# Mixture-of-experts kernel: GpSimd issues each tile's scatter ahead of a later tile's gather

## The chip, the cores and the metric

The kernel runs on one core of a Trainium2 chip. A time is device microseconds of one execution, and the median of several executions is compared. A profiled execution gives the trace from which the rows below are read.

## The reference, cut to what matters

A batch of 16 blocks of 128 tokens with 256 features each goes through a dense layer with a low-rank adapter that is chosen per block. The result h goes through a mixture of experts: of 32 experts, each token takes the four with the highest score, with softmax weights that are scaled to sum to one. Beside the large experts there are 16 small ones, each shared by two large ones. The result is added to x.

```python
def _routing(x2d, gate_w):
    logits = x2d @ gate_w.T
    rw = jax.nn.softmax(logits, axis=-1)
    scores = jax.nn.sigmoid(logits)
    _, sel = jax.lax.top_k(scores, TOP_K)          # 4 of 32
    w = jnp.take_along_axis(rw, sel, axis=-1)
    return w / w.sum(axis=-1, keepdims=True), sel

def _moe(x2d, Wg, Wu, Wd, cw):
    g = jnp.einsum('th,ehi->eti', x2d, Wg)
    u = jnp.einsum('th,ehi->eti', x2d, Wu)
    a = jax.nn.silu(g) * u * cw.T[:, :, None]
    return jnp.einsum('eti,eih->th', a, Wd)

h = cond(x, W, A, Bm, scalings, adapter_idx)       # dense layer and low-rank adapter
large = _moe(h, Wg, Wu, Wd, cw_large)              # 32 experts, 96 wide
small = _moe(h, cWg, cWu, cWd, cw_small)           # 16 experts, 128 wide, sel // 2
out = x + large + 0.05 * small
```

## The kernel before

The kernel has three stages. In the first, four groups of four blocks are loaded, the dense layer and the adapter are computed, the rows h are written to a DRAM tensor (`h_rows`), and the routing is worked out: which token goes to which row of which tile. A tile is 128 rows that all go to one expert; 95 tiles (`TILES`) are enough for any routing. Two tables say for each tile which token each row has (`gather_table`) and where its result goes (`scatter_table`).

The second stage, the expert stage, runs over the 95 tiles. It is written out by hand for each engine, with semaphores between them; TensorE, ScalarE and VectorE go in passes of four tiles (`UNROLL`), most of them in a loop, while GpSimd's 95 steps are written out one after the other. For a tile t:

- GpSimd gathers its 128 rows of h into one of four buffers of `h_tile` by an indirect DMA (line 371).
- TensorE transposes them (line 920) into PSUM, which counts up `tileT_ready`; VectorE and ScalarE copy and split the transposed rows (lines 721, 452 and 713).
- TensorE multiplies with the up weights of the large and the small expert (lines 935 and 947), ScalarE applies silu (line 460), VectorE multiplies (line 729), TensorE transposes the hidden rows (lines 955 and 956), VectorE copies them (lines 737 and 738).
- TensorE multiplies with the down weights (lines 965 and 967). ScalarE copies the result into one of four buffers of `h_sb` (line 468), which counts up `down_copied`.
- GpSimd scatters that buffer to the rows of `y_rows` in DRAM by an indirect DMA (line 377).

TensorE works ahead of itself. In its pass over tile t its queue holds, in this order: the first half of the up matmuls of tile t+1, the transposes of the hidden rows of tile t, the transposes of the rows of tile t+2, the second half of the up matmuls of tile t+1, and the down matmuls of tile t. The transposes of tile t+2 wait for its gather:

```python
transpose_hidden(t, j)
if ahead(j, last, before_last):
    transpose_tile(*at(i, j, 2))
if upper:
    up(1, t + 1, j + 1, coming).then_inc(up_ready, 1)
down(t, j, experts[j], first=first and j < 2)
```

At the head of each pass of four tiles TensorE's sequencer reads the numbers of the next experts from a table. Beside the first eight tiles VectorE also computes the routing weights (lines 758 to 787).

The four buffers of `h_tile` are free again for tile t+4 when tile t has been transposed; ScalarE writes a buffer of `h_sb` again when the scatter of four tiles ago has landed. GpSimd issues the first four gathers ahead of its loop over the tiles. In the loop before the change, a step first waits for the transposes of tile t and issues the gather of tile t+4, then waits for ScalarE's copy of the results of tile t and issues its scatter.

In the third stage, when all scatters have landed, SyncE loads the rows of `y_rows` back, VectorE adds them up with their weights (line 800), and the result is stored.

Of the kernel before, what the change touches and what calls it, by code (L numbers as in the profile page):

```python
# [36 lines left out]
def moe_kernel(nc, x_blocks, x_rows, adapter_index, cond_w, cond_a, cond_b, scalings, gate,  # L37
               large_up, small_up, large_down, small_down, cond_rank, out):
    GROUPS, _, KC, _ = x_blocks.shape
    BLOCKS = GROUPS * UNROLL  # L40
    D = KC * P
# [40 lines left out]
    with ExitStack() as ctx:  # L82
# [3 lines left out]
        def sem(name):  # L86
            return ctx.enter_context(nc.semaphore(name))
# [164 lines left out]
        down_copied = sem("down_copied")  # L252
# [80 lines left out]
        @block.gpsimd  # L333
        def _(pool):
            pool.iota(part_index[:, :], [[1, 1]], base=0, channel_multiplier=1,
                      allow_small_or_imprecise_dtypes=True).then_inc(iotas_made, 1)
            pool.iota(iota_row[:, :], [[1, P]], base=0, channel_multiplier=0,
                      allow_small_or_imprecise_dtypes=True).then_inc(iotas_made, 1)
            pool.iota(iota_half[:, :], [[1, P]], base=0, channel_multiplier=0,
                      allow_small_or_imprecise_dtypes=True).then_inc(iotas_made, 1)  # L340

            pool.iota(token_value[:, :], [[P, BLOCKS]], base=1, channel_multiplier=1,
                      allow_small_or_imprecise_dtypes=True).then_inc(iotas_made, 1)
            pool.iota(expert_key[:, :], [[KEY_STEP, EXPERTS]], base=KEY_STEP, channel_multiplier=0,
                      allow_small_or_imprecise_dtypes=True).then_inc(iotas_made, 1)

            pool.iota(empty_value[:, :], [[0, COLUMNS // SPARE], [P, SPARE]], base=TOP_K * TOKENS + 1,
                      channel_multiplier=1, allow_small_or_imprecise_dtypes=True).then_inc(iotas_made, 1)
            pool.memset(ones[:, :], 1.0).then_inc(constants_made, 1)
            pool.memset(zeros[:, :], 0.0).then_inc(constants_made, 1)  # L350

            pool.memset(reset_e[:, :, 1:EXPERTS], 1.0).then_inc(constants_made, 1)
            pool.memset(reset_e[:, :, 0:1], 0.0).then_inc(constants_made, 1)
            pool.memset(reset_b[:, :, 1:UNROLL], 1.0).then_inc(constants_made, 1)
            pool.memset(reset_b[:, :, 0:1], 0.0).then_inc(constants_made, 1)
            pool.memset(chosen_before[:, 0, :], 0.0).then_inc(constants_made, 1)
            pool.memset(score[:, :, EXPERTS:], FILLER).then_inc(constants_made, 1)
            pool.memset(wanted[:, :, TOP_K:], FILLER).then_inc(constants_made, 1)

            pool.wait_ge(iotas_made, 6)
            for b in range(BLOCKS):
                pool.wait_ge(rows_placed, b // UNROLL + 1)
                for k in range(TOP_K - POOL_HOTS, TOP_K):
                    ins = pool.tensor_scalar(row_hot[:, b, k, :], iota_half[:, :], slot_row[:, b, k:k + 1],  # L366
                                             token_value[:, b:b + 1], ALU.is_equal, ALU.mult)
                ins.then_inc(pool_row_hots, 1)

            def gather(t):  # L370
                pool.indirect_dma_start(  # L371
                    h_tile[:, t % UNROLL, :], None, h_dram[:, :],
                    bass.IndirectOffsetOnAxis(gather_table[:, t:t + 1].bitcast(U32), 0))\
                    .then_inc(gathered[t % UNROLL], 16)

            def scatter(t):
                pool.indirect_dma_start(  # L377
                    y_dram[:, :], bass.IndirectOffsetOnAxis(scatter_table[:, t:t + 1].bitcast(U32), 0),
                    y_sb[:, t % UNROLL, :], None).then_inc(scattered[t % UNROLL], 16)


            for c in range(POOL_SPLITS):
                pool.wait_ge(w_high_made, c + 1)
                pool.tensor_tensor(w_low[:, c], w_small_up[:, c], w_high[:, c].bitcast(F32), ALU.subtract)\
                    .then_inc(low_by_pool, 1)


            pool.wait_ge(tables_written, 1)
            for j in range(UNROLL):
                pool.wait_ge(h_stored[j], 16 * GROUPS)  # L390
            for t in range(UNROLL):
                gather(t)

            for t in range(TILES):
                if t + UNROLL < TILES:

                    pool.wait_ge(tileT_ready, t + 1)
                    gather(t + UNROLL)

                pool.wait_ge(down_copied, t + 1)  # L400
                scatter(t)

        @block.scalar
        def _(act):
# [402 lines left out]
        def _(pe):  # L807
# [116 lines left out]
            def load_experts(i):  # L924

                _, experts = nc.values_load_multi_w_load_instructions(
                    expert_table[0:1, bass.ds(i, 1), 0:UNROLL + 1].rearrange("p o u -> p (o u)"), engines=[PE_ENGINE],
                    min_val=0, max_val=EXPERTS - 1, skip_runtime_bounds_check_because="the table is clamped to it")
                return [(e, e // 2) for e in experts]
# [128 lines left out]
```

## Time and profile before

| | |
|---|---|
| median of three runs | 417.43 us (413.9 to 417.94) |
| profiled execution, its time | 415.45 us |
| its span, first to last instruction | 413.6 us |
| mean granted clock of TensorE | 0.897 |
| TensorE busy | 319.8 us (77% of the span) |
| VectorE busy | 246.9 us (60%) |
| GpSimd busy | 238.3 us (58%) |
| ScalarE busy | 127.6 us (31%) |

A time is compared with a time and a span with a span; 1.9 us of the profiled execution lie around its span. Busy shares are means over stages with different limits: TensorE's 77% holds a first stage with long waits and a third one in which it does nothing. Times in the rows are microseconds from the start of the span; PE is TensorE, PEld its weight loads, DVE VectorE, ACT ScalarE, POOL GpSimd.

### The profile page before, as it was taken

How to read it: one execution, taken by the hardware profiler on the slowest of the kernel's cores; microseconds unless marked ns; L12 is line 12 of the kernel's file. 1: busy time of each engine (PE TensorE's matmuls, PEld its weight loads, DVE VectorE, ACT ScalarE, POOL GpSimd, SP SyncE). 2: the span in 40 equal slices, each digit the busy share in tenths (PEclk: the TensorE clock that was granted, in tenths of full speed). 3: DMA queues.
4: the chain of work that ended last, by engine and by line, in shares of the span. 5: the costliest groups of instructions: out<-in, count | busy, mean ns of one | idle time of the engine just before them, and what ended most of it. 6: DMA issues, size and time to landing. Idle time of an engine off the chain costs nothing.

```text
span 413.6 us, 7785 instructions
## 1 busy us (share of the span) xinstructions
PE 319.8 (77%) x1951; PEld 276.5 (67%) x1952; DVE 246.9 (60%) x777; ACT 127.6 (31%) x337; POOL 238.3 (58%) x263
## 2 busy tenths in 40 slices
PE   3999824609979999999999999999999999990000
PEld 1555422308868888888889888898888988980000
DVE  2166779995786555555555555555555555542997
ACT  1313232334333333343343333333334333330000
POOL 2018999933656666667666666676766666640000
PEclk9999855558999999999999999999999999996555
DMA  8999795001224444232222232233222222216993
GB/s 288 227 283 337 255 338 257 0 26 53 90 76 152 126 138 130 89 97 93 89 89 89 89 94 86 88 101 101 89 89 89 94 90 95 90 65 195 359 381 106
DMA packets 30795, 58.12 MB, mean 140 GB/s; under 512 B 5152, under 2 KB 21792, under 8 KB 30560
## 3 DMA queue, kind: packets, MB, share of 16 engines
q1 hardware_dynamic: 21664, 33.08, 24.8%
q0 software_dynamic: 9120, 24.92, 18.8%
q8 instruction: 4, 0.07, 0.1%
q14 instruction: 7, 0.06, 0.0%
HBM read 41.33 MB, written 16.65 MB: 140 GB/s over the span
## 4 chain that ended last, share of the span: by engine, by line
PE 66%; DVE 19%; issue 6%; DMA 5%; SPq 2%; ACT 1%; POOL 1%; DVEq 0%; POOLq 0%; ACTq 0%
PE bank L935 16%; PE bank L947 16%; PE bank L965 10%; PE bank L967 10%; DVE x_sb L800 7%; PE bank L920 5%; PE bank L955 2%; PE bank L956 2%; DMA h_rows<-h_sb 2%; PE bank L907 1%; PE bank L818 1%; DVE tile_hot L651 1%; DMA y_back<-y_rows 1%; PE bank L830 1%; DVE score L548 1%
## 5 line engine op out<-in xcount | busy, mean ns | idle before, releaser
L377 POOL DMA_INDIRECT y_rows<-h_sb,scatter_table x95 | 94.2, 992 | 69.8 <-ACT h_sb L468 66.4
L371 POOL DMA_INDIRECT h_tile<-h_rows,gather_table x95 | 92.5, 973 | 35.3 <-issue 22.8
L935 PE MATMUL bank<-w_large_up,tileT 128*128 x380 | 95.8, 334 | 10.4 <-issue 10.2
L452 ACT ACTIVATE tileT_high<-tileT 128x256 fp32r<-128x256 f32 x95 | 39.6, 417 | 140.6 <-DVE tileT L721 140.6
L947 PE MATMUL bank<-w_high,tileT_high 128*128 x190 | 79.6, 419 | 0.0
L935 PEld LDWEIGHTS bank<-w_large_up,tileT 128*128 128x128 f32 x380 | 63.0, 191 | 23.1 <-issue 19.1
L737 DVE COPY hiddenT<-bank 96x128 f32<-96x128 f32 x95 | 27.3, 287 | 74.3 <-PE bank L956 74.1
L713 DVE TENSOR_TENSOR tileT_low<-tileT,tileT_high 128x256 fp32r<-128x256 f32 x95 | 40.4, 425 | 45.9 <-ACT tileT_high L452 45.9
L965 PE MATMUL bank<-w_large_down,hiddenT 96*128 x190 | 58.9, 391 | 4.6 <-DVE hiddenT L738 4.6
L366 POOL TENSOR_SCALAR row_hot<-iota_half,slot_row,token_value 128x128 f16<-128x128 f16 x48 | 40.9, 863 | 30.1 <-DVE slot_row L600 30.1
L967 PE MATMUL bank<-w_small_down,hiddenT 128*128 x190 | 56.6, 378 | 0.0
L947 PE MATMUL bank<-w_low,tileT_high 128*128 x190 | 53.8, 283 | 0.0
L468 ACT ACTIVATE h_sb<-bank 128x256 f32<-128x256 f32 x95 | 36.4, 384 | 38.3 <-PE bank L967 38.3
L920 PE MATMUL bank<-identity,h_tile 128*128 128x128 f32 x190 | 36.9, 276 | 10.7 <-DMA h_tile<-h_rows,gather_table 10.7
L967 PEld LDWEIGHTS bank<-w_small_down,hiddenT 128*128 128x128 f32 x190 | 36.0, 189 | 5.2
L721 DVE COPY tileT<-bank 128x256 f32<-128x256 f32 x95 | 39.0, 410 | 0.0
L947 PE MATMUL bank<-w_high,tileT_low 128*128 x190 | 37.7, 280 | 0.0
L729 DVE TENSOR_TENSOR hidden<-silu_g,bank 128x224 f32<-128x224 f32 x95 | 36.1, 380 | 2.0 <-ACT silu_g L460 2.0
L947 PEld LDWEIGHTS bank<-w_low,tileT_high 128*128 128x128 f32 x190 | 36.4, 192 | 0.0
L947 PEld LDWEIGHTS bank<-w_high,tileT_high 128*128 128x128 f32 x190 | 36.3, 191 | 0.0
L800 DVE SCALAR_TENSOR_TENSOR x_sb<-y_back,route_weight,x_sb 128x256 f32<-128x256 f32 x64 | 29.7, 484 | 10.5 <-DMA y_back<-y_rows 8.7
L965 PEld LDWEIGHTS bank<-w_large_down,hiddenT 96*128 96x128 f32 x190 | 28.9, 189 | 6.4 <-issue 5.8
(132 smaller groups left out, 404.4 us busy)
## 6 DMA issues: line engine op xcount, KB each, us to landing
y_back<-y_rows SPq DMA_DIRECT2D x16, 512.0 KB, 7.2
w_large_up<-large_up SPq DMA_DIRECT2D x16, 384.0 KB, 6.2
w_small_up<-small_up SPq DMA_DIRECT2D x1, 4096.0 KB, 14.9
w_large_down<-large_down SPq DMA_DIRECT2D x1, 3072.0 KB, 20.5
xT<-x_blocks SPq DMA_DIRECT2D x4, 512.0 KB, 5.0
w_small_down<-small_down SPq DMA_DIRECT2D x16, 128.0 KB, 6.0
h_rows<-h_sb SPq DMA_DIRECT2D x16, 128.0 KB, 5.6
x_sb<-x_rows SPq DMA_DIRECT2D x16, 128.0 KB, 2.3
```

The source lines that it names most:

```text
L366: ins = pool.tensor_scalar(row_hot[:, b, k, :], iota_half[:, :], slot_row[:, b, k:k + 1], token_value[:, b:b + 1], ALU.is_equal, ALU.mult)
L371: pool.indirect_dma_start(h_tile[:, t % UNROLL, :], None, h_dram[:, :], bass.IndirectOffsetOnAxis(gather_table[:, t:t + 1].bitcast(U32), 0))\
L377: pool.indirect_dma_start(y_dram[:, :], bass.IndirectOffsetOnAxis(scatter_table[:, t:t + 1].bitcast(U32), 0), y_sb[:, t % UNROLL, :], None ...
L452: nc.scalar.activation(tileT_high[:, j % 2, :, :], tileT[:, j % 2, :, :], ACT.Copy)\
L713: dve.tensor_tensor(tileT_low[:, j % 2, :, :], tileT[:, j % 2, :, :], tileT_high[:, j % 2, :, :].bitcast(F32), ALU.subtract).then_inc(low_ ...
L721: dve.tensor_copy(tileT[:, j % 2, :, :], bank[j % 2][:, 0:D].rearrange("p (c t) -> p c t", c=KC))\
L800: ins = dve.scalar_tensor_tensor(x_sb[:, b, :], y_back[:, j, k, :], route_weight[:, k, b:b + 1], x_sb[:, b, :], ALU.mult, ALU.add)
L920: last = pe.transpose(bank[j % 2][:, c * P:(c + 1) * P], h_tile[:, j, c * P:(c + 1) * P], identity[:, :])
L935: pe.matmul(halves[:, :, 0:INTER], tileT[:, j % 2, c, :], w_large_up[:, bass.ds(e, 1), c, :].rearrange("p o (h i) -> p (o h) i", h=2), sta ...
L947: last = pe.matmul(halves[:, :, INTER:HID], rows[:, j % 2, part, :], w[:, bass.ds(chunk, 1), part, :].rearrange("p o (h i) -> p (o h) i", ...
L965: pe.matmul(bank[6 + j % 2][:, 0:D], hiddenT[0:INTER, j % 2, 0, :], w_large_down[:, bass.ds(e, 1), :].rearrange("p o d -> p (o d)"), start ...
L967: pe.matmul(bank[6 + j % 2][:, 0:D], hiddenT[:, j % 2, 1, :], w_small_down[:, bass.ds(chunk, 1), :].rearrange("p o d -> p (o d)"), start=F ...
```

## The change

Within a step of GpSimd's loop the two halves change places. The scatter of tile t is issued first, after its wait; then comes the wait for the transposes of tile t and the gather of tile t+4. The four gathers ahead of the loop, the number of instructions, all buffers and all other engines stay as they are.

```diff
             for t in range(TILES):
+                pool.wait_ge(down_copied, t + 1)
+                scatter(t)
                 if t + UNROLL < TILES:
 
                     pool.wait_ge(tileT_ready, t + 1)
                     gather(t + UNROLL)
-
-                pool.wait_ge(down_copied, t + 1)
-                scatter(t)
```

## Rows read from the trace of the kernel before

**Rows 1.** The page: busy tenths of TensorE and its granted clock, in 40 slices.

```profile
PE   3999824609979999999999999999999999990000
PEclk9999855558999999999999999999999999996555
```

**Rows 2.** The page: the chain that ended last, by line.

```profile
PE bank L935 16%; PE bank L947 16%; PE bank L965 10%; PE bank L967 10%; DVE x_sb L800 7%; PE bank L920 5%; PE bank L955 2%; PE bank L956 2%; DMA h_rows<-h_sb 2%; PE bank L907 1%; PE bank L818 1%; DVE tile_hot L651 1%; DMA y_back<-y_rows 1%; PE bank L830 1%; DVE score L548 1%
```

**Rows 3.** Waits from 140 to 360 us: us in total, times, longest us.

```profile
POOL y_rows L377 <- ACT h_sb L468: 43.9, 71, 1.6
...
PE bank L935 <- issue: 8.9, 18, 0.7
```

**Rows 4.** Instructions on `h_tile`, 140 to 360 us: the gathers, and issue to landing.

```profile
L371 POOL DMA_INDIRECT h_tile<-h_rows,gather_table x77: 970/970/974, 141.4 to 359.3; - x77
...
DMA to landing us min/median/max: 2.6/2.8/2.8
```

**Rows 5.** Line 377, the scatters: who waited for them (an empty list).

```profile
L377 POOL DMA_INDIRECT y_rows<-h_sb,scatter_table x95: 969/987/1234, 100.5 to 373.3; - x95
...
who waited for it (us, times):
busy tenths in 40 slices 0000000001323333323323333332333333330000
```

**Rows 6.** The chain that ended last, 89 to 97 us: start, us, what.

```profile
90.61 2.89 DMA h_tile<-h_rows,gather_table
...
93.55 0.69 PE bank L920 x2
94.23 0.65 PE bank L935 x2
```

**Rows 7.** Timeline, 250 to 262 us: start, us, engine, line; idle before and releaser.

```profile
253.14 0.97 POOL L371 DMA_INDIRECT h_tile<-h_rows,gather_table  x1 [0.30 <-PE bank L920]
...
255.28 0.38 PE L920 MATMUL bank<-identity,h_tile 128*128 128x128 f32 x2
...
255.44 0.99 POOL L377 DMA_INDIRECT y_rows<-h_sb,scatter_table  x1 [1.33 <-ACT h_sb L468]
...
256.73 0.60 PE L967 MATMUL bank<-w_small_down,hiddenT 128*128 x2
256.73 0.97 POOL L371 DMA_INDIRECT h_tile<-h_rows,gather_table  x1 [0.30 <-issue]
...
257.36 0.38 ACT L468 ACTIVATE h_sb<-bank 128x256 f32<-128x256 f32 x1 [0.37 <-PE bank L967]
...
257.94 0.38 PE L920 MATMUL bank<-identity,h_tile 128*128 128x128 f32 x2
...
258.02 0.99 POOL L377 DMA_INDIRECT y_rows<-h_sb,scatter_table  x1 [0.32 <-ACT h_sb L468]
```

**Rows 8.** GpSimd's timeline: the scatters of tiles 0, 3, 8, 54 and 92.

```profile
100.53 1.00 POOL L377 DMA_INDIRECT y_rows<-h_sb,scatter_table  x1 [5.14 <-ACT h_sb L468]
...
108.53 1.00 POOL L377 DMA_INDIRECT y_rows<-h_sb,scatter_table  x1 [0.39 <-ACT h_sb L468]
...
128.35 0.99 POOL L377 DMA_INDIRECT y_rows<-h_sb,scatter_table  x1 [2.38 <-ACT h_sb L468]
...
262.16 1.23 POOL L377 DMA_INDIRECT y_rows<-h_sb,scatter_table  x1 [1.88 <-issue]
...
368.64 0.97 POOL L377 DMA_INDIRECT y_rows<-h_sb,scatter_table  x1 [1.68 <-ACT h_sb L468]
```

**Rows 9.** Windows: length, busy time of each engine, PEclk, DMA share, GB/s.

```profile
114.00:125.00 11.00, 8.59 (x52) 7.54 (x53) 9.27 (x24) 3.14 (x9) 6.00 (x7) 1.00 0.23 72
```

**Rows 10.** The chain that ended last, 140 to 165 us.

```profile
142.96 0.33 PE bank L935 x2
```

**Rows 11.** TensorE's timeline: a pair of down matmuls behind a wait, one without.

```profile
115.07 0.69 PE L965 MATMUL bank<-w_large_down,hiddenT 96*128 x2 [1.37 <-DVE hiddenT L738]
...
129.20 0.59 PE L965 MATMUL bank<-w_large_down,hiddenT 96*128 x2
```

## Prediction

> **What bounds the kernel now.** The page comes first: TensorE is busy in nine tenths or more of nearly every slice of the expert stage, at the full granted clock, and below that before it and after it [rows 1]. The chain that ended last confirms it: its largest shares are matmul lines of that stage [rows 2]. So the stage between the first scatter and the last one is set by TensorE, and what matters is what can make TensorE wait there.
>
> Next come the waits, taken for the middle of that stage (140 to 360 us). The only idle time of TensorE that the list shows is 8.9 us of "issue" in 18 places, the reading of the next four experts at the head of each pass of the loop. No wait of TensorE for a gather is in the list, while GpSimd itself waited 43.9 us for ScalarE's copies of the results [rows 3]. A gather lands 2.8 us after its instruction starts (2.6 to 2.8 in this stretch), of which 0.97 us are the instruction [rows 4]. The scatter has nobody waiting for it: the list under that heading is empty [rows 5].
>
> What a late gather does is to be seen at the start of the stage: the gather of tile 1 was issued at 90.61, took 2.89 us to land, and the transposes of TensorE began at 93.55, 0.05 us after it landed [rows 6]. So TensorE follows a gather's landing at once.
>
> **How far ahead the gathers run.** Number the scatters S0 to S94 and the gathers G0 to G94 by tile. Before, GpSimd's order is G4, S0, G5, S1, G6 and so on. The condition on G(t+4), that tile t has been transposed, was met two tiles earlier, so G(t+5) goes out right behind S(t). TensorE transposes tile t+2 during its pass over tile t, so G(t+5) is needed in the pass over tile t+3: **three tiles after the scatter that it stands behind.** The timeline shows one step [rows 7]: S52 starts at 255.44 and G57 behind it at 256.73. The gather one step earlier, G56 at 253.14, lands about 253.14 + 2.80 = 255.94 and is used at 257.94, in the pass over tile 54: 2.00 us to spare.
>
> **The change, part by part.** Nothing is added or removed; one gather per tile moves behind one wait and one scatter. Three things follow.
>
> *The scatter goes first.* S(t) no longer has a gather ahead of it. Nobody waits for a scatter but ScalarE four tiles on and the final loads [rows 5], and the last four scatters have no gather ahead of them in either version. Gain: 0.
>
> *The wait for the transpose* now stands behind the scatter. It was met long before, and the instruction issues as now, 1.29 us after its scatter starts (256.73 − 255.44) [rows 7]. Cost: 0; what covers it is the two-tile lead of the transposes.
>
> *The gather moves by a whole tile.* G56 now stands behind S52 in place of S51. If S52 stayed where it is, G56 would start at 256.73 and land at 259.53, where TensorE wants it at 257.94: 1.59 us late. This doesn't happen once. S(t) waits for ScalarE's copy of tile t, that for the down matmuls of tile t, and these stand in TensorE's queue behind the transposes of tile t+2, which wait for G(t+2). After the change G(t+2) stands behind S(t−2). So **a loop closes over two tiles**: scatter, gather, transposes, down matmuls, copy, scatter. It can't be faster than the sum of its links. Before, the same loop closed over three tiles, and TensorE hid it.
>
> The links, by rows 7 except where another group is named:
> - scatter's start to gather's start: 1.29 us (255.44 to 256.73)
> - gather's start to landing: 2.80 us, the median; 2.6 to 2.89 at the ends [rows 4, 6]
> - landing to TensorE's start: 0.05 us [rows 6]
> - TensorE starting again after a wait: the trace has no wait for a gather at this clock. The nearest rows: a pair of down matmuls takes 0.69 us behind a wait and 0.59 without one [rows 11]. Bounds 0, if the stall hides the start, and 0.2, if both pairs of the stretch pay it; I take one such step, 0.10.
> - transposes' start to the next scatter's start: 255.28 to 258.02 = 2.74 us. In it the down matmuls end at 256.73 + 0.60 = 257.33, ScalarE copies from 257.36 for 0.38, and 0.28 us later the scatter starts. No other wait hides in this link: the copy of the hidden rows, which before follows close on TensorE, gets the stall to finish in.
>
> Sum 1.29 + 2.80 + 0.05 + 0.10 + 2.74 = **6.98 us for two tiles, 3.49 a tile.** TensorE alone needs 2.66 for a plain tile (255.28 to 257.94) and 3.59 where a pass of the loop begins (253.14 to 256.73, read from the gathers), so at most 6.25 for two; the 0.93 us at the head of a pass lies inside the stall. GpSimd alone needs no more than 2.58 a tile (255.44 to 258.02, with hardly a wait in it), 5.16 for two. The gather loop is the longest of the three, so it binds.
>
> For the landing the trace shows 2.8 us [rows 4]. The Trainium skill, page "DMA: Bandwidth & Descriptors", section "Anatomy of one DMA — SWDGE (gpsimd) path", gives about 2.0 us plus the bytes over 436 GB/s, which for 128 KB is an estimate of 2.3 us; with it in place of 2.80 the pair would take 6.48 and the kernel about 451 us. The trace doesn't agree, and its 2.8 is used.
>
> *From S0 to the end.* S0 starts at 100.53 and S8 at 128.35 [rows 8]; between them VectorE also computes the routing weights, which stretches the tiles. By the gather loop alone S8 can't come before 100.53 + 4 × 6.98 = 128.45. If the stretch from S3 to S8 keeps its 19.82 us (108.53 to 128.35) behind an S3 at 100.53 + 6.98 + 2.66 = 110.17, S8 comes at 129.99. I take 130.0, as VectorE's work is of the same length; it is 1.65 later than now. From S8 to S92 are 84 tiles: now 368.64 − 128.35 = 240.29 us, 2.861 a tile; then 42 × 6.98 = 293.2, so +52.9. S93 and S94 wait for no gather that is late, and the tail behind them is as it is.
>
> One more: GpSimd once stood 1.88 us without a cause that the profile shows, ahead of S54 at 262.16 [rows 8]. Before, the two microseconds to spare took it up. Now such a stop lies in the loop: 4.14 us between S53 and S54 (258.02 to 262.16) in place of 2.66, +1.5. Bounds 0 (it falls on the half of a pair that has room) and 1.5; I take 1.5.
>
> **Sum:** 1.65 + 52.9 + 1.5 = +56.0 us. The profiled execution took 415.45 us (span 413.6), so 471.5; the median of the runs is 417.43, 2 us higher. I say 472, 13% slower.
>
> **The rivals.**
>
> *TensorE's clock falls.* TensorE would be busy for about 5.32 of 6.98 us, 76%, with a stall of some 1.6 us in every pair. For the clock holding: from 114 to 125 us TensorE was busy 8.59 of 11 us, 78%, with stalls for VectorE, and the granted clock stayed 1.00, its level of 2.4 GHz [rows 9]. Against: early in the kernel it stood at the other level, 1.2 GHz, while TensorE was partly idle [rows 1]. If it falls, a pair of up matmuls takes 0.65 us [rows 6] in place of 0.33 [rows 10], so a tile 2.66 × 1.97 + 0.23 = 5.47 us and TensorE binds, without stalls; full activity then brings the clock back, as it did in the tenth slice, from 93 us [rows 1]. With half the 84 tiles at each level: 84 × (4.48 − 2.861) = +136, and with the other terms about 554 us. The Trainium skill, page "TensorE: Matmul & The Clock Gate", section "A second HAM failure mode: psum-queue depth-cycling", tells of a kernel whose short, frequent idle gaps made the clock swing between its two levels, which speaks for this rival; the stretch of 114 to 125 us, with a gap of 1.37 us [rows 11], does not agree with it. Chance 5%.
>
> *The lead is enough, or is lost only once: not slower.* Four buffers could let the gathers run ahead again after the first late one, and then the price is 1.6 us once: 417 us. It decides at a pair's loop of 2 × 2.861 = 5.72 us: the five links would have to be 1.26 us shorter, the gather landing in 1.54 us. Nothing in the trace lands so fast (2.6 is the least), and the order in the queue lets no gather pass its scatter. Chance 4%: 3 for no change, 1 for a gain.
>
> *The gather lands sooner when TensorE is stalled*, since less else is read then: the least seen, 2.6, gives 42 × 0.2 = 8.4 us less, 463; half a microsecond less than the median, 2.3, gives 21 less, 451. Below 459 with 5%.
>
> **How the numbers follow.** The forecast, the loop over two tiles at about 7 us, has 86%. Its bounds: landing 2.6 to 2.89 gives −8.4 to +3.8; starting again 0 to 0.2 gives ±4.2; the start of the stage −1.5; the stop −1.5; the median over the profiled time +2. All the low ones together give 456, all the high ones 482; the low corner needs every bound at once, and a second stop of GpSimd would add 1.5. The range is 459 to 484. It leaves out the clock, the sooner landing and the case of no change. A difference under 1%, about 4 us, is what this kernel's measurement can't tell from none. Slower by over 1%: 0.96; within: 0.03; faster: 0.01.
>
> **What would show it.** In the changed kernel's waits TensorE's transposes wait for the gather some 45 times, 1.2 to 1.8 us each, where before no such wait is in the stage. Scatters come in pairs, about 2.7 and 4.3 us apart, 7.0 from the first of a pair to the next; GpSimd's gather starts 1.29 us behind its scatter; ScalarE's and VectorE's times stay; the granted clock in the stage stays 1.00; the tail behind S94 has its old length. The prediction is wrong if a pair takes under 5.8 us, if the landing is far from 2.8, or if the clock in the stage is below 1.

## The result, and the profile after

The changed kernel takes 469.8 us in the median of four runs (468.46 to 470.39), the kernel before 416.3 us on the same occasion. The ratio is 1.129, with a 95% interval of 1.122 to 1.136: 53.5 us more. The profiled execution took 470.39 us with a span of 468.6 us, 55.0 us more than the span before.

The page of the changed kernel, beside [rows 1] and [rows 2]: busy tenths of TensorE, its granted clock, and the chain that ended last by line. Line numbers behind the change are one lower than before.

```profile
PE   4989427188888888888888788788788779774000
...
PEclk9989655579999999999999999999999999998555
...
DMA h_tile<-h_rows,gather_table 26%; POOL y_rows L377 9%; DVE x_sb L799 6%; PE bank L946 5%; PE bank L966 4%; PE bank L964 4%; PE bank L919 4%; PE bank L934 4%; ACT h_sb L467 4%; DMA h_rows<-h_sb 2%; PE bank L829 2%; PE bank L817 2%; DVE tile_hot L650 1%; PE bank L906 1%; DMA y_back<-y_rows 1%
```

The nines of TensorE in the expert stage have become eights and sevens, while the clock is as high as it was. The chain, which was a row of matmul lines, now begins with the gather's transfer, and the scatter comes second.

The waits from 140 to 420 us, beside [rows 3], and the landing of the gathers in that stretch, beside [rows 4]:

```profile
POOL y_rows L377 <- ACT h_sb L467: 97.0, 80, 2.2
...
PEld bank L919 <- DMA h_tile<-h_rows,gather_table: 53.4, 52, 1.7
PE bank L919 <- DMA h_tile<-h_rows,gather_table: 40.9, 47, 1.5
```

```profile
DMA to landing us min/median/max: 2.6/2.8/3.0
```

The second and third line had no counterpart before: TensorE (third line) waits for the gather 47 times in 81 tiles. The gather itself is no slower, 2.8 us in the median as before. It is only asked for later.

One turn of the chain that ended last in the changed kernel (start, us, what), beside the links that were read from [rows 6, 7]:

```profile
256.88 0.99 POOL y_rows L377
257.87 0.30 issue
258.17 2.76 DMA h_tile<-h_rows,gather_table
260.93 0.04 issue
260.98 0.44 PE bank L919 x2
...
262.65 0.45 PE bank L966 x2
263.10 0.02 issue
263.12 0.39 ACT h_sb L467
263.51 0.27 issue
263.78 0.99 POOL y_rows L377
```

This is the loop, from scatter to scatter in 263.78 − 256.88 = 6.90 us, with nothing between its links. The matmul lines that are left out lie between the transposes and the last down matmuls.

GpSimd's scatters of the changed kernel, beside [rows 8]: those of tiles 0, 8, 42, 43, 44, 92 and 94.

```profile
101.86 1.00 POOL L377 DMA_INDIRECT y_rows<-h_sb,scatter_table  x1 [6.79 <-ACT h_sb L467]
...
131.30 0.99 POOL L377 DMA_INDIRECT y_rows<-h_sb,scatter_table  x1 [2.22 <-ACT h_sb L467]
...
249.84 0.99 POOL L377 DMA_INDIRECT y_rows<-h_sb,scatter_table  x1 [2.08 <-ACT h_sb L467]
...
252.51 0.99 POOL L377 DMA_INDIRECT y_rows<-h_sb,scatter_table  x1 [0.41 <-ACT h_sb L467]
...
256.88 0.99 POOL L377 DMA_INDIRECT y_rows<-h_sb,scatter_table  x1 [2.10 <-ACT h_sb L467]
...
423.65 0.99 POOL L377 DMA_INDIRECT y_rows<-h_sb,scatter_table  x1 [3.26 <-ACT h_sb L467]
...
428.30 0.97 POOL L377 DMA_INDIRECT y_rows<-h_sb,scatter_table  x1 [1.12 <-ACT h_sb L467]
```

From S8 to S92 are 423.65 − 131.30 = 292.35 us for 42 pairs of tiles: 6.96 us a pair, 3.48 a tile, where it was 2.86. That stretch alone is 52.06 us longer than before. Here the scatters come in pairs, 2.67 and 4.37 us apart: the first of a pair lets TensorE run on, the second waits for the loop to come round.

The windows view of the changed kernel (length, busy time of each engine with its count, PEclk, DMA share, GB/s), beside [rows 9]:

```profile
140.00:420.00 280.00, 231.77 (x1450) 202.87 (x1449) 128.97 (x404) 86.16 (x243) 158.12 (x162) 1.00 0.25 80
```

TensorE is counted busy for 83% of that stretch and its granted clock is 1.00 in the mean: none of the loss there is clock.

### The profile page after: what moved, and what is told of

The parts are those of the page before. It is cut to its first block, busy times and chain, and to the rows that moved or that the text cites. A ratio compares the mean times of both kernels' runs of the same rounds, so it can differ in the third digit from the quotient of the medians.

```text
span 468.6 us, 7785 instructions
## 1 busy us (share of the span) xinstructions
PE 332.2 (71%) x1951; PEld 274.4 (59%) x1952; DVE 252.7 (54%) x777; ACT 129.6 (28%) x337; POOL 238.2 (51%) x263
## 4 chain that ended last, share of the span: by engine, by line
DMA 30%; PE 28%; DVE 17%; POOL 10%; issue 9%; ACT 4%; SPq 1%; DVEq 0%; ACTq 0%; POOLq 0%
DMA h_tile<-h_rows,gather_table 26%; POOL y_rows L377 9%; DVE x_sb L799 6%; PE bank L946 5%; PE bank L966 4%; PE bank L964 4%; PE bank L919 4%; PE bank L934 4%; ACT h_sb L467 4%; DMA h_rows<-h_sb 2%; PE bank L829 2%; PE bank L817 2%; DVE tile_hot L650 1%; PE bank L906 1%; DMA y_back<-y_rows 1%
## 5 line engine op out<-in xcount | busy, mean ns | idle before, releaser
L919 PE MATMUL bank<-identity,h_tile 128*128 128x128 f32 x190 | 40.7, 296 | 57.8 <-DMA h_tile<-h_rows,gather_table 57.6
L919 PEld LDWEIGHTS bank<-identity,h_tile 128*128 128x128 f32 x190 | 20.5, 143 | 73.6 <-DMA h_tile<-h_rows,gather_table 62.7
L964 PE MATMUL bank<-w_large_down,hiddenT 96*128 x190 | 57.1, 381 | 2.7 <-DVE hiddenT L737 2.7
L946 PEld LDWEIGHTS bank<-w_low,tileT_high 128*128 128x128 f32 x190 | 36.5, 192 | 0.0
L946 PEld LDWEIGHTS bank<-w_high,tileT_high 128*128 128x128 f32 x190 | 36.5, 192 | 0.0
```

The costliest lines, as they stand in the source:

```text
L919: last = pe.transpose(bank[j % 2][:, c * P:(c + 1) * P], h_tile[:, j, c * P:(c + 1) * P], identity[:, :])
L946: last = pe.matmul(halves[:, :, INTER:HID], rows[:, j % 2, part, :], w[:, bass.ds(chunk, 1), part, :].rearrange("p o (h i) -> p (o h) i", ...
L964: pe.matmul(bank[6 + j % 2][:, 0:D], hiddenT[0:INTER, j % 2, 0, :], w_large_down[:, bass.ds(e, 1), :].rearrange("p o d -> p (o d)"), start ...
```

## Experiments

The theory: the time of a tile is the larger of TensorE's own 2.86 us and the gather loop's 6.96 us over the number of tiles between the scatter that a gather stands behind and the pass that transposes it. The rival: every gather that is issued a tile later costs a price of its own, 53.5 us over 91 tiles or 0.59 us each. Each run is compared with the kernel before on the same occasion. The first table gives what each measured; the column "S8 to S92" is read from the scatters of its profiled run.

| run | median us | ratio to before, 95% interval | S8 to S92, us |
|---|---|---|---|
| kernel before | 415.3 to 416.3 | | 240.29 |
| changed kernel | 469.8 | 1.129 (1.122 to 1.136) | 292.35 |
| e1, loop over one tile | 929.8 (one run) | | 719.14 |
| e2, swap in even tiles | 470.7 | 1.132 (1.125 to 1.140) | 293.21 |
| e3, swap in the first of four | 452.3 | 1.087 (1.080 to 1.094) | 275.40 |
| e4, swap in the third of four | 432.6 | 1.042 (1.035 to 1.049) | 257.63 |
| e5, loop over four tiles | 416.1 | 1.002 (0.999 to 1.005) | 240.38 |
| e6, wait first, then gather | 419.3 | 1.010 (1.004 to 1.017) | 243.06 |
| e7, changed, copy in quarters | 484.8 | 1.162 (1.153 to 1.171) | 306.88 |
| e8, before, copy in quarters | 411.3 | 0.989 (0.984 to 0.995) | 236.48 |
| e9, before, scatter later | 413.8 | 0.998 (0.996 to 1.000) | 239.06 |
| e10, before, copy later | 410.5 | 0.989 (0.987 to 0.991) | 235.79 |

### e1: the gather one tile later again

```diff
-                if t + UNROLL < TILES:
-                    pool.wait_ge(tileT_ready, t + 1)
-                    gather(t + UNROLL)
+                if 1 <= t and t + UNROLL - 1 < TILES:
+                    pool.wait_ge(tileT_ready, t)
+                    gather(t + UNROLL - 1)
```

> The gather of tile t+4 stands behind the scatter of tile t+1, one tile later again than in the changed kernel. Theory (a loop over the links scatter, gather, transposes, down matmuls, copy, 6.96 us long, closed over as many tiles as lie between the scatter and the transposes): the loop closes over one tile, so 6.96 us a tile; with S1 at about 104 us, 91 tiles to S92 and 47 us behind it, 104 + 633 + 47 = 784 us if the granted clock stays 1.00. TensorE would be busy under 40% of the time; if its clock falls to the lower level, the 1.7 us of matmuls in the loop double and a tile takes 8.6 us, 930 us in all. Rival (each gather that is issued a tile later costs the same 0.59 us a tile as the first step did, 53.5 us over 91 tiles): 523 us.

Measured 929.8 us: the loop over one tile, and with the clock fallen part of the time. The windows view of this run, and one turn of its chain:

```profile
140.00:800.00 660.00, 374.16 (x1386) 327.95 (x1386) 136.14 (x393) 89.24 (x231) 150.54 (x154) 0.69 0.11 34
```

```profile
403.77 0.97 POOL y_rows L377
404.74 0.30 issue
405.05 2.75 DMA h_tile<-h_rows,gather_table
...
407.84 0.69 PE bank L919 x2
...
410.88 0.58 PE bank L966 x2
411.46 0.02 issue
411.48 0.39 ACT h_sb L467
411.87 0.27 issue
412.14 0.97 POOL y_rows L377
```

A turn takes 8.37 us and serves one tile (719.14 / 84 = 8.56 in the mean). The links are those of the changed kernel but for one: from the start of the transposes to the end of the down matmuls it is 411.46 − 407.84 = 3.62 us, where the changed kernel has 263.10 − 260.98 = 2.12. The granted clock of the stage is 0.69 in the mean. In this turn it is 0.96 during the wait for the gather (405.0 to 407.8 us), 0.50 while the matmuls run (407.8 to 411.0) and 0.99 behind them (411.0 to 412.0): it goes from 2.4 to 1.2 GHz and back, and does so again in the next turn. Here TensorE is counted busy for 57% of the stage (374.16 of 660 us) and waits in every turn; in the changed kernel, busy for 83% and waiting in 47 of 81 tiles, the clock stayed at 2.4. With the Trainium skill, page "TensorE: Matmul & The Clock Gate", section "HAM oscillation — how this bites in real kernels", in which matmuls that wait for a transfer in every step lose the high clock again and again, the trace of this run agrees. The rival's 523 us is far off.

### e2, e3 and e4: the swap in some tiles only

```diff
             for t in range(TILES):
-                pool.wait_ge(down_copied, t + 1)
-                scatter(t)
+                first = t % 2 == 0          # e3: t % 4 == 0, e4: t % 4 == 2
+                if first:
+                    pool.wait_ge(down_copied, t + 1)
+                    scatter(t)
                 if t + UNROLL < TILES:
                     pool.wait_ge(tileT_ready, t + 1)
                     gather(t + UNROLL)
+                if not first:
+                    pool.wait_ge(down_copied, t + 1)
+                    scatter(t)
```

> The two halves change places in the steps of even tiles alone. Theory: the gathers of even tiles stand two tiles behind their use, those of odd tiles three; the loop over the even tiles is closed as before and sets the pace for all, so the whole loss stays: about 469 us, ratio 1.12 to 1.13. Rival (each swapped step costs 0.59 us for itself): half the loss, about 443 us, ratio 1.065.

> The halves change places in the steps of tiles 0, 4, 8 and so on alone. Theory: from the first to the third tile of a pass the loop binds, 6.96 us; from the third to the next first one TensorE binds with 2.66 + 3.59 = 6.2 us, the head of a pass in it: 13.1 to 13.2 us for four tiles in place of 11.45, so 22 passes x 1.7 = +37 us, about 453 us, ratio 1.09. Rival (each swapped step costs 0.59 us): a quarter of the loss, about 430 us, ratio 1.03.

> The halves change places in the steps of tiles 2, 6, 10 and so on alone. Theory: the loop binds from the third tile of a pass to the first of the next one, 6.96 us, in which the head of a pass lies and is hidden; the other two tiles take 5.3 us by TensorE: 12.25 us for four tiles in place of 11.45, so 22 x 0.8 = +17 us, about 433 us, ratio 1.04, 20 us less than with the swap in the first step of four, at the same number of swaps. Rival (each swapped step costs 0.59 us): 430 us, and the same as with the first of four.

Half of the swaps cost as much as all of them (470.7 us against 469.8), as expected if one loop over the even tiles holds the odd ones too. And the same number of swaps costs 36.5 us in one place and 16.8 in another. The scatters show why; first e3, from the first tile of a pass, then e4, from the third.

```profile
303.25 0.98 POOL L377 DMA_INDIRECT y_rows<-h_sb,scatter_table  x1 [2.60 <-ACT h_sb L472]
...
307.10 1.00 POOL L377 DMA_INDIRECT y_rows<-h_sb,scatter_table  x1 [0.30 <-issue]
...
310.19 1.00 POOL L377 DMA_INDIRECT y_rows<-h_sb,scatter_table  x1 [0.83 <-ACT h_sb L472]
...
312.86 0.99 POOL L377 DMA_INDIRECT y_rows<-h_sb,scatter_table  x1 [0.40 <-ACT h_sb L472]
```

```profile
304.57 0.98 POOL L377 DMA_INDIRECT y_rows<-h_sb,scatter_table  x1 [1.66 <-ACT h_sb L472]
...
308.42 1.00 POOL L377 DMA_INDIRECT y_rows<-h_sb,scatter_table  x1 [0.30 <-issue]
...
311.57 1.00 POOL L377 DMA_INDIRECT y_rows<-h_sb,scatter_table  x1 [0.89 <-ACT h_sb L472]
...
314.15 1.00 POOL L377 DMA_INDIRECT y_rows<-h_sb,scatter_table  x1 [0.32 <-ACT h_sb L472]
```

In both, the swapped pair takes the loop: 310.19 − 303.25 = 6.94 and 311.57 − 304.57 = 7.00 us. In e4 the head of the pass, 0.93 us on TensorE, lies in that pair and is hidden by the wait; in e3 it lies in the other pair and is paid on top. The rival, 0.59 us a swap, said 443, 430 and 430 us, and fails in two of the three; in e4 it lies within 3 us of what was measured, so that run alone would not have told them apart.

### e5: the gather one tile earlier than before

```diff
-            for t in range(TILES):
+            for t in range(2):
+                pool.wait_ge(tileT_ready, t + 1)
+                gather(t + UNROLL)
+            for t in range(TILES):
                 pool.wait_ge(down_copied, t + 1)
                 scatter(t)
-                if t + UNROLL < TILES:
-                    pool.wait_ge(tileT_ready, t + 1)
-                    gather(t + UNROLL)
+                if t + UNROLL + 2 < TILES:
+                    pool.wait_ge(tileT_ready, t + 3)
+                    gather(t + UNROLL + 2)
```

> The gather of tile t+6 stands behind the scatter of tile t: one tile earlier than in the kernel before, as early as the four buffers allow. Theory: the loop closes over four tiles, 6.96 / 4 = 1.74 us a tile, far below TensorE's 2.86, as the three-tile loop with 2.32 was already: no change against the kernel before, 416 us, ratio 0.99 to 1.01. Rival (an earlier gather is worth something at every step, as the later one cost something): up to 0.59 us a tile less, down to 363 us.

No change: 416.1 us against 415.3, and 240.38 us from S8 to S92 against 240.29. Once the loop is shorter than TensorE's own work, further lead is worth nothing. Here too the scatter stands ahead of the gather in the text of the step, so that order alone costs nothing: what counts is which tile's gather follows which scatter.

### e6: behind the wait, but ahead of the scatter

```diff
                 pool.wait_ge(down_copied, t + 1)
-                scatter(t)
                 if t + UNROLL < TILES:
                     pool.wait_ge(tileT_ready, t + 1)
                     gather(t + UNROLL)
+                scatter(t)
```

> In every step the wait for the copy of the results comes first, as in the changed kernel, then the gather of tile t+4, then the scatter of tile t. The gather still waits for the copy, but not for the scatter's issue of 1.29 us. Theory: the loop over two tiles stays but loses that link, 6.96 - 1.29 = 5.67 us; TensorE's own two tiles take 5.3, or 6.2 with the head of a pass, so it binds only in part: 420 to 424 us, ratio 1.01 to 1.02. Rival (the wait for the results in front of the gather is the whole cost, or any gather that is one tile late costs its 0.59 us): about 470 us.

Measured 419.3 us, just under the range that was expected, and 50 us below the changed kernel. The gather waits for the same copy and is still a tile late in the order; all that is gone is the scatter's 1.29 us in front of it. The gathers of this run, every second one:

```profile
302.83 0.97 POOL L371 DMA_INDIRECT h_tile<-h_rows,gather_table  x1 [1.08 <-ACT h_sb L467]
...
308.33 0.97 POOL L371 DMA_INDIRECT h_tile<-h_rows,gather_table  x1 [0.65 <-ACT h_sb L467]
...
314.34 0.97 POOL L371 DMA_INDIRECT h_tile<-h_rows,gather_table  x1 [1.04 <-ACT h_sb L467]
```

A pair takes 5.50 and 6.01 us, and all TensorE's waits for a gather from 140 to 360 us come to 1.3 us, where the changed kernel has 32.5 in the same stretch. So some 50 of the 53.5 us go with one link: with 6.96 us the loop is 1.2 us above TensorE's 5.72 for a pair, with 5.67 it is about even. That a gather is issued a tile later costs little by itself, but more than the 2.8 us that are left from S8 to S92. For TensorE's idle time at the head of a pass is shorter in this run, 4.1 us in 17 places where the kernel before has 8.9 in 18 [rows 3]; against e8 below, in which it is as short, the 84 tiles take 243.06 − 236.48 = 6.6 us more. What these 6.6 us are made of is not shown.

### e7 and e8: a longer copy in either kernel

```diff
-                nc.scalar.activation(y_sb[:, j, :], bank[6 + j % 2][:, 0:D], ACT.Copy)\
-                    .then_inc(down_copied, 1)
+                for n in range(4):
+                    q = slice(n * D // 4, (n + 1) * D // 4)
+                    ins = nc.scalar.activation(y_sb[:, j, q], bank[6 + j % 2][:, q], ACT.Copy)
+                ins.then_inc(down_copied, 1)
```

> The changed kernel with ScalarE's copy of the results in four instructions of 64 columns in place of one of 256. If the copy takes x us longer by the trace (an estimate from its 0.38 us for 256 columns: 0.3 to 0.6), theory: the copy is a link of the loop, so 46 pairs of tiles each take x longer, +14 to +28 us, 484 to 498 us, ratio against the kernel before 1.16 to 1.20. Rival (ScalarE is off the path, busy 28% of the span; the loss lies in the gathers alone): 470 us, ratio 1.13.

> The kernel before with the same longer copy. Theory: the loop closes over three tiles and has (8.58 - 6.96) = 1.6 us to spare, so it takes up to 0.6 us without a change: 416 us, ratio 0.995 to 1.01 (the last tile alone pays it once). Rival (a longer copy costs at every tile whatever the order): +28 to +57 us.

In the changed kernel the copy in quarters costs 15.0 us (484.8 against 469.8). One turn of the chain of e7, and then its one slow turn, a gather and the transposes behind it:

```profile
246.40 0.58 ACT h_sb L469 x4
...
248.53 2.95 DMA h_tile<-h_rows,gather_table
```

```profile
343.55 1.21 POOL L371 DMA_INDIRECT h_tile<-h_rows,gather_table  x1 [0.30 <-issue]
...
347.21 0.69 PE L921 MATMUL bank<-identity,h_tile 128*128 128x128 f32 x2 [1.65 <-DMA h_tile<-h_rows,gather_table]
```

The copy takes 0.58 us in place of 0.39: 0.19 more, less than the 0.3 to 0.6 that was expected, and 0.19 × 46 = 8.7 us in all. Its effect stands alone from S10 to S30, where the gathers of the chain land in 2.7 to 2.8 us as in the changed kernel: a pair takes (210.87 − 139.46) / 10 = 7.14 us, 0.18 more than 6.96. So the copy is a link of the loop, as the theory has it. Further on a second effect is added: from S36 to S66 a pair takes (342.26 − 232.55) / 15 = 7.31 us, as the gathers of the chain land in 2.76 to 3.05 us, most of them 0.1 to 0.3 later than the 2.77 of the changed kernel. There the gather's own instruction takes up to 1.22 us in every second tile; why is not shown. Once, the gather issued at 343.55 us landed only after 3.62 us, and behind that wait the granted clock was 0.50 from 347 to 350 us (the pair of transposes above took 0.69 us): 9.53 us for that pair, some 2.3 more than its neighbours. That the whole lies in the range that was expected, 484 to 498 us, is luck in its size: the copy alone gives little more than half of it.

In the kernel before, the longer copy was expected to do nothing. It made the kernel 1.1% faster. The loop over three tiles explains why nothing was lost, and not why something was gained.

### e9 and e10: where the gain of e8 comes from

In e8 TensorE's idle time at the head of a pass is shorter. The kernel before, at the heads at 251.65 and 262.91 us (start, us, engine, line; in brackets the idle time before it):

```profile
250.48 0.97 POOL L371 DMA_INDIRECT h_tile<-h_rows,gather_table  x1 [0.30 <-issue]
...
251.65 0.42 PE L935 MATMUL bank<-w_large_up,tileT 128*128 x1 [0.50 <-issue]
```

```profile
262.16 1.23 POOL L377 DMA_INDIRECT y_rows<-h_sb,scatter_table  x1 [1.88 <-issue]
...
262.91 0.59 PE L935 MATMUL bank<-w_large_up,tileT 128*128 x2 [0.26 <-issue]
```

Of 18 heads, 14 have a gap of 0.49 to 0.52 us, the first two 0.65 and 0.69, and two 0.26: those at 262.91 and 274.21, when GpSimd was late after its stop. In e8 all 18 have 0.25 to 0.31. So either GpSimd's place in its scatters and gathers sets the gap, or the shorter ScalarE instructions do. Two edits of the kernel before tell these apart; in e9 only GpSimd is later, in e10 ScalarE's copy is whole and only later. Both are shown in one cut:

```diff
+        extra = sb("extra", [P, UNROLL, 64])    # e10
...
                 pool.wait_ge(down_copied, t + 1)
+                pool.wait_ge(hiddenT_ready, min(t + 2, TILES))    # e9
                 scatter(t)
...
+                nc.scalar.activation(extra[:, j, :], bank[6 + j % 2][:, 0:64], ACT.Copy)    # e10
                 nc.scalar.activation(y_sb[:, j, :], bank[6 + j % 2][:, 0:D], ACT.Copy)\
                     .then_inc(down_copied, 1)
```

> The kernel before, in which the scatter of tile t also waits for the transposes of the hidden rows of tile t+1, some 0.4 us later than the copy, 1.1 us at the end of a pass. ScalarE's copy is one instruction of 256 columns again. In the kernel before with the copy in quarters TensorE's gap at the head of a pass was 0.26 us where it is 0.50 before, and it was 0.26 before too in the two passes in which GpSimd was late (at 262.9 and 274.2 us). Theory A (where GpSimd stands in its scatters and gathers, relative to TensorE's head of a pass, sets that gap): the gap falls to about 0.26, 22 x 0.24 = 5 us less, about 411 us, ratio 0.99. Theory B (the shorter instructions of ScalarE do it): the gap stays 0.50, 416 us or, as the scatter itself is later, a little above.

> The kernel before with one more ScalarE instruction of 64 columns into a scratch buffer ahead of each copy of the results; the copy itself stays one instruction of 256 columns and ends 0.15 to 0.25 us later, as with quarters (0.19). Theory A (GpSimd's phase): gap 0.26, about 411 us. Theory B (it is the splitting of the copy): gap 0.50, 416 us.

The gap falls in both: 0.16 to 0.27 us in e9, 0.25 to 0.31 in e10. The head in e9:

```profile
248.65 0.97 POOL L371 DMA_INDIRECT h_tile<-h_rows,gather_table  x1 [0.30 <-issue]
...
248.71 0.59 PE L936 MATMUL bank<-w_large_up,tileT 128*128 x2 [0.26 <-issue]
```

ScalarE's instructions in e9 are those of the kernel before, so it is GpSimd's place that matters: theory A. A pass takes 11.26 us there (237.44 to 248.71 from head to head) in place of 11.50. The 411 us did not come in e9, 413.8: two of its passes take 11.85 and 13.26 us, and in the second TensorE waits 1.8 us for a gather that stands behind the scatter of tile 54, ahead of which GpSimd stood 2.98 us, a stop like the one of [rows 8] that the shorter lead no longer covers:

```profile
261.19 1.00 POOL L377 DMA_INDIRECT y_rows<-h_sb,scatter_table  x1 [2.98 <-PE bank L957]
```

The wait that this line names was over when the transposes of tile 55 were done, before 258 us. e10 has the whole gain, 410.5 us, a ratio of 0.989 (0.987 to 0.991); it and e8 are faster than both kernels. What the register reads at the head of a pass share with GpSimd's indirect DMAs no run shows; it stays open.

## Why the prediction was right

**The step that carries it**, the loop that closes over two tiles, is shown: by the chain, in which its five links stand one behind the other, and by the runs that lengthen it (e1, e7), shorten it (e6), or close it in some tiles only (e2 to e4).

**Its sum** was forecast at 6.98 us a pair and measured at 6.96. Link by link, in the turn shown above: scatter to gather 258.17 − 256.88 = 1.29 us (forecast 1.29); landing 2.76 (2.80); landing to TensorE 0.05 (0.05); transposes to the next scatter 263.78 − 260.98 = 2.80, where 2.74 and 0.10 for starting again were forecast. The estimate of 2.3 us for the landing, worked out from the Trainium skill's page "DMA: Bandwidth & Descriptors", section "Anatomy of one DMA — SWDGE (gpsimd) path", does not hold here: counted from the start of GpSimd's instruction, as in [rows 4], the median is 2.8 us again.

**The terms.** S8 to S92: +52.06 us (forecast +52.9). S0 to S8: 29.44 us (forecast 29.47). S94 to the end of the span: 428.30 to 468.6, 40.3 us, as before (373.30 to 413.6). Two small things missed. The stop of GpSimd was sized at 1.5 us: S55 came 3.00 us after S54 in place of about 2.6, and S54 to S56 took 7.44 us in place of 6.96, so it cost 0.5 us, between the bounds of 0 and 1.5. Even so the 84 tiles took 0.85 us less than was forecast for them without a stop. And S0 itself came 1.33 us later (101.86 against 100.53), which was not forecast and is no part of the change: in the other runs it lies between 99.57 and 102.27. That the two nearly cancel is luck: 55.0 us measured between the spans, 56.0 forecast.

**The shape.** Pairs of about 2.7 and 4.3 us were forecast. They are there up to S4 and from about S36 on; from S8 to S35 the scatters come 2.8 to 3.3 and 3.7 to 4.3 us apart, and up to about S26 TensorE waits for the gathers of both halves. The sum of a pair is the same, 6.96 us from S10 to S40 (138.42 to 242.87). The waits were mis-sized: from 140 to 420 us there are 47 of 0.87 us in the mean, where some 45 of 1.2 to 1.8 were forecast. From 230 us on they are 1.27 to 1.47 us in the pairs that hold no head of a pass and 0.54 to 1.07 in those that hold one. The prediction had the 0.93 us of the head inside the stall, but sized the waits as if no pair had it.

**The gains and costs put at nothing.** Nothing was gained from the earlier scatter. Neither that nor the wait for the transposes was tried alone; the 1.29 us from scatter to gather is unchanged, and e5, with both in the same order, has the time of the kernel before.

**The rivals.** The clock stayed at 1.00 in the stage of the changed kernel. The Trainium skill's rule of short idle gaps that make the clock swing, page "TensorE: Matmul & The Clock Gate", section "A second HAM failure mode: psum-queue depth-cycling", which was given 5%, does not show there. In e1 the clock falls behind TensorE's waits for the gather, 3.7 us each in the mean (285.5 us in 77), and in e7 it fell once, behind one of 1.65 us, though the wait before it, of 1.77 us, left it at 1.00. What sets these falls is not shown. The lead was not regained: the last pairs before S92 take 6.9 us like those in the middle. The gather did not land sooner.

## What to carry to other kernels

Ask for a prefetch not only how early it is issued, but behind which event, and how many steps lie from that event to its use: if the two close a loop, the step can't be shorter than the loop's links over that number. Sum the links from the trace and hold them against the bottleneck engine's own time for as many steps. Above that line every link costs its full length over the number of steps; well below it, neither more lead (e5) nor 0.19 us more on a link (e8) cost anything. Here, moving one instruction, 1.29 us of the loop, was worth 50 us of 470 (e6).

## What the runs showed of the hardware that was not expected

TensorE's idle time at the head of a pass, in which its sequencer reads the next experts' numbers, is about 0.50 us in most passes of the kernel before and about 0.26 in e8 to e10, and which of the two depends on where GpSimd stands in its scatters and gathers: with scatters and gathers both a few tenths later, the kernel before becomes 1.1% faster (e8, e10). And one gather of the same size takes GpSimd 0.97 us in the kernel before, but 1.06 us in the median of e8 and e10 and up to 1.22 in e7, without a change to it; the runs do not show why.
